# Another order of the last stages of a step in a fused pre-norm attention and ffn block

### Which function is being tuned?

```python
def block(x):                                  # _layernorm: no gain, eps 1e-5
    h = _layernorm(x)
    q = h @ Wq + bq                            # 512 -> 512
    kv = (h @ Wdown + bdown) @ Wup + bup       # 512 -> 128 -> 1024
    k, v = jnp.split(kv.reshape(B, T, 16, 64), 2, axis=-1)
    q, k = apply_rope(q.reshape(B, T, 16, 32)), apply_rope(k)
    att = _softmax(jnp.einsum('bthd,btgd->bthg', q, k) / jnp.sqrt(32.))
    x = x + jnp.einsum('bthg,btgd->bthd', att, v).reshape(B, T, 512) @ Wout + bout
    s = jnp.einsum('btd,dm->btm', _layernorm(x), Win) + bin_      # m = 64
    g = jnp.einsum('btmh,mh->btm', relu(s[..., None] * W1 + b1), W2) + b2   # h = 16
    return x + g @ Wout2 + bout2
```

### Which lines change?

TensorE runs both output products, then the W2 sums, the transposes, the head outputs, the ffn output, and then the next step's scores, whose waits stand ahead of the last matmul of the ffn output. VectorE adds x1 and takes the statistics of each tile at once, ahead of the low part of g, and the copy that stood between the statistics and their aggregation is gone. ScalarE normalises the next block and sums the one behind it ahead of the g copies, and copies the x2 transposes ahead of the exponentials and the latent between them.

```diff
@@ -113,7 +113,6 @@
         neg_mean = sb("neg_mean", [P, TILES])
         square_sum = sb("square_sum", [P, TILES])
-        wait_copy = sb("wait_copy", [P, TILES, 2])
         shift1 = sb("shift1", [P, TILES])
         rstd1 = sb("rstd1", [P, TILES])
@@ -203,7 +202,6 @@
         v_turned = sem("v_turned")
         v_ready = sem("v_ready")
-        scores_begun = sem("scores_begun")
         s_done = sem("s_done")
         s_maxed = sem("s_maxed")
@@ -545,15 +543,15 @@
                 nc.scalar.activation(rows, rows, ACT.Exp, scale=SCALE).then_inc(p_exped, 1)
-            def relus(b):
-                wait_block(act, g_done, TILES, b - 1)
-                wait_block(act, s_ready, 1, b)
-                for n in range(HALF_I):
+            def relus(b, half):
+                if half == 0:
+                    wait_block(act, g_done, TILES, b - 1)
+                    wait_block(act, s_ready, 1, b)
+                for n in range(HALF_I // 2 * half, HALF_I // 2 * half + HALF_I // 2):
                     last = nc.scalar.activation(h_ffn[:, n, :], s_ffn[:, :], ACT.Relu,
                                                 bias=b1_col[:, n:n + 1], scale=w1_col[:, n:n + 1])
-                    if n % (HALF_I // 2) == HALF_I // 2 - 1:
-                        last.then_inc(h_ready, 1)
+                last.then_inc(h_ready, 1)
             def ln2_apply(b, par):
@@ -610,14 +608,14 @@
                 if live(s - 3):
                     ln2_apply(s - 3, 1 - par)
+                    copy_hi(s - 3, x2T_done, x2T[HI], x2T_hi, BANK_OT)
                 if live(s - 1):
                     exps(s - 1, 0)
-                if live(s - 3):
-                    copy_hi(s - 3, x2T_done, x2T[HI], x2T_hi, BANK_OT)
+                if live(s):
+                    latent_hi(s)
                 if live(s - 1):
                     exps(s - 1, 1)
                 if live(s):
-                    latent_hi(s)
                     latent_v_hi(s)
                     latent_v_lo(s)
@@ -628,12 +626,14 @@
                 if live(s - 3):
                     ffn_input_biased(s - 3)
-                    relus(s - 3)
-                    g_high(s - 3)
+                    relus(s - 3, 0)
+                    relus(s - 3, 1)
                 if live(s + 1):
                     ln1_apply(s + 1, 1 - par)
                 if live(s + 2):
                     ln1_sums(s + 2, par)
+                if live(s - 3):
+                    g_high(s - 3)
                 if live(s + 1):
                     copy_hi(s + 1, xT_done, xT[HI], xT_hi, BANK_XT)
@@ -645,12 +645,14 @@
                 copy_hi(e, x2T_done, x2T[HI], x2T_hi, BANK_OT)
                 ffn_input_biased(e)
-                relus(e)
+                relus(e, 0)
+                relus(e, 1)
                 ln2_apply(f, f % 2)
                 copy_hi(f, x2T_done, x2T[HI], x2T_hi, BANK_OT)
                 g_high(e)
                 ffn_input_biased(f)
-                relus(f)
+                relus(f, 0)
+                relus(f, 1)
                 g_high(f)
@@ -677,15 +679,6 @@
                                             ALU.subtract).then_inc(ready, 1)
-            def ln_stats(b, tile_of, stats, bn_done, mean_var, var_ready):
-                for t in range(TILES):
-                    nc.vector.bn_stats(stats[:, t, :], tile_of(t)).then_inc(bn_done, 1)
-                wait_block(dve, bn_done, TILES, b)
-                nc.vector.tensor_copy(wait_copy[:, :, :], stats[:, :, 0:2])
-                for t in range(TILES):
-                    nc.vector.bn_aggr(mean_var[:, t, :], stats[:, t, :]).then_inc(var_ready, 1)
             def turn(b, done, col, bank, turned, tiles=range(TILES)):
@@ -763,10 +756,12 @@
                                         prob[:, t].rearrange("p (n o) g -> p n o g", o=2)).then_inc(p_turned, 1)
-            def g_low(b):
+            def g_low(b, s):
                 for t in range(TILES):
                     wait_half(g_hi, b, t)
+                    if t == 1 and live(s - 2):
+                        ln2_stats_done(s - 2)
                     rows = slice(M * t, M * t + M)
                     nc.vector.scalar_tensor_tensor(out=g_parts[M:2 * M, t, :], in0=ps[rows, BANK_OT + t, 0:P],
@@ -781,10 +776,16 @@
                                             ALU.add).then_inc(x1_ready, 1)
-            def ln2_stats(b):
-                wait_block(dve, x1_ready, TILES, b)
-                ln_stats(b, lambda t: x1[:, t, :], stats2, ln2_bn, mean_var2, ln2_var)
+                    wait_half(x1_ready, b, t)
+                    nc.vector.bn_stats(stats2[:, t, :], x1[:, t, :]).then_inc(ln2_bn, 1)
+            def ln2_stats_done(b):
+                wait_block(dve, ln2_bn, TILES, b)
+            def ln2_aggregate(b):
+                for t in range(TILES):
+                    nc.vector.bn_aggr(mean_var2[:, t, :], stats2[:, t, :]).then_inc(ln2_var, 1)
             def add_out(b, par):
@@ -832,12 +833,14 @@
                 if at(s, 1):
                     weights_low(W_Q, W_2)
-                if live(s - 3):
-                    g_low(s - 3)
                 if live(s - 2):
                     add_x1(s - 2, par)
+                if live(s - 3):
+                    g_low(s - 3, s)
+                elif live(s - 2):
+                    ln2_stats_done(s - 2)
                 if live(s - 2):
-                    ln2_stats(s - 2)
+                    ln2_aggregate(s - 2)
                 if live(s + 1):
                     split_lo(s + 1, xT_hi, xT[HI], xT[LO], xT_split, BANK_XT)
@@ -849,11 +852,12 @@
                 split_lo(e, x2T_hi, x2T[HI], x2T[LO], x2T_split, BANK_OT)
                 add_x1(f, f % 2)
-                ln2_stats(f)
+                ln2_stats_done(f)
+                ln2_aggregate(f)
                 split_lo(f, x2T_hi, x2T[HI], x2T[LO], x2T_split, BANK_OT)
-                g_low(e)
+                g_low(e, STEPS + 2)
                 add_out(e, e % 2)
-                g_low(f)
+                g_low(f, STEPS + 2)
                 add_out(f, f % 2)
@@ -886,12 +890,14 @@
                 transposes(xn, BANK_XT, xT_done)
-            def scores(b):
+            def scores_waits(b):
                 wait_block(pe, q_ready, 1, b)
                 wait_block(pe, kdiag_in, 16 * QUAD, b)
                 wait_bank(pe, *((x1_ready, TILES, b - 2), (q_turned, TILES, b))[isinstance(b, int) and b < 2:])
-                pe.sem_inc(scores_begun, 1)
+            def scores(b):
                 for t in range(TILES):
@@ -1007,13 +1013,15 @@
                     last.then_inc(o_done, 1)
-            def ffn_output(b, *bank_users):
+            def ffn_output(b, waits_of_next, *bank_users):
                 weights(b, W_2)
...
                 for t in range(TILES):
                     for w in (HI, LO):
+                        if waits_of_next and (t, w) == (TILES - 1, LO):
+                            waits_of_next()
                         last = nc.tensor.matmul(ps[:, BANK_OT + t, :], g_parts[:, t, :], w2o[w][:, :],
                                                 start=(w == HI), stop=(w == LO))
@@ -1026,6 +1034,7 @@
                 q_product(0, 1)
                 xT_transposes(1)
+                scores_waits(0)
             def step(s, par):
@@ -1046,16 +1055,17 @@
                 if live(s - 2):
                     out_product(s - 2, 0, (s_centered, TILES, s - 1))
+                    out_product(s - 2, 1, (s_centered, TILES, s - 1))
                 if live(s - 3):
                     hidden_sums(s - 3, (oT_split, 2, s - 2))
-                if live(s - 2):
-                    out_product(s - 2, 1, (s_centered, TILES, s - 1))
                 if live(s + 1):
                     xT_transposes(s + 1)
+                if live(s - 1):
+                    head_outputs(s - 1)
                 if live(s - 3):
-                    ffn_output(s - 3, (oT_split, 2, s - 2))
-                if live(s - 1):
-                    head_outputs(s - 1)
+                    ffn_output(s - 3, (lambda: scores_waits(s)) if live(s) else None, (oT_split, 2, s - 2))
+                elif live(s):
+                    scores_waits(s)
             def tail(e, f):
@@ -1067,9 +1077,9 @@
                 hidden_sums(e, (x2T_split, 2, f))
                 ffn_input(f, (s_ready, 1, e))
-                ffn_output(e, (x2T_split, 2, f))
+                ffn_output(e, None, (x2T_split, 2, f))
                 hidden_sums(f, (out_summed, TILES, e))
-                ffn_output(f, (out_summed, TILES, e))
+                ffn_output(f, None, (out_summed, TILES, e))
             pe.wait_ge(consts_set, 7)
```

### What does the profiler show before the change?

One profiled execution on the slowest core, in us unless ns is written; L12 is line 12 of the kernel. 1 busy time (PEld: TensorE's weight loads), 2 busy tenths in 40 slices (PEclk: granted clock), 3 DMA queues, 4 the chain that ended last, 5 costly groups with the idle time before them and its releaser, 6 DMA issues.

```text
span 907.0 us, 26620 instructions
## 1 busy us (share of the span) xinstructions
PE 853.2 (94%) x10752; PEld 718.9 (79%) x10752; DVE 758.4 (84%) x1165; ACT 530.7 (59%) x1096; POOL 541.2 (60%) x527
## 2 busy tenths in 40 slices
PE   4888999999999999999999999999999999999755
PEld 3667888788888888888888888888888888888644
DVE  4696888888888899888888988888899888888732
ACT  5634656476565656656565576565656756554443
POOL 3576655557665666666556757665566666566330
PEclk9998999999999999999999999999999999999976
DMA  8332323233322332333133233322332333222201
GB/s 249 101 83 77 102 58 88 82 98 102 104 63 76 104 95 86 97 104 86 53 104 104 81 96 100 104 63 76 104 98 84 96 104 92 55 75 76 66 24 47
DMA packets 36116, 80.65 MB, mean 89 GB/s; under 512 B 13424, under 2 KB 13936, under 8 KB 36080
## 3 DMA queue, kind: packets, MB, share of 16 engines
q1 hardware_dynamic: 36080, 80.13, 29.6%
HBM read 38.16 MB, written 16.78 MB: 61 GB/s over the span
## 4 chain that ended last, share of the span: by engine, by line
PE 90%; DVE 5%; ACT 2%; issue 1%; POOL 1%; DMA 0%; ACTq 0%; POOLq 0%
PE ps L992 21%; PE ps L932 19%; PE ps L879 10%; PE ps L976 9%; PE ps L957 7%; PE ps L1005 6%; PE ps L915 6%; PE ps L901 5%; PE ps L943 5%; PE ps L1017 3%; ACT h_ffn L553 0%; DMA x_tok<-in_L_attn_x_dram 0%; ACT xn L515 0%; DVE k_col L693 0%; ACT x_unread L530 0%
## 5 line engine op out<-in xcount | busy, mean ns | idle before, releaser
L400 POOL TENSOR_TENSOR k_col<-k_col,bk_col 128x1024 f32<-128x1024 f32 x32 | 77.3, 2415 | 116.7 <-DVE k_col L693 116.7
L553 ACT ACTIVATE h_ffn<-s_ffn,b_col,w_col 128x256 f32<-128x256 f32 x256 | 129.7, 589 | 2.9
L595 ACT ACTIVATE g_parts<-ps,b_col 64x128 fp32r<-64x128 f32 x64 | 23.3, 364 | 158.8 <-PE ps L957 158.0
L434 POOL TENSOR_TENSOR prob<-prob,p_rsum 128x512 f32<-128x512 f32 x64 | 66.8, 1065 | 73.7 <-DVE p_rsum L757 73.7
L515 ACT ACTIVATE out_tok<-x,shift,rstd 128x512 f32<-128x512 f32 x64 | 48.7, 808 | 67.6 <-POOL shift L394 67.6
L782 DVE TENSOR_TENSOR x<-ps,x_res 128x512 f32<-128x512 f32 x64 | 44.2, 691 | 41.2 <-PE ps L992 40.3
L400 POOL TENSOR_TENSOR v_col<-v_col,bv_col 128x1024 f32<-128x1024 f32 x32 | 77.4, 2420 | 0.0
L452 POOL TENSOR_TENSOR x1b<-x,bo_row 128x1024 f32<-128x1024 f32 x32 | 76.9, 2403 | 0.0
L444 POOL TENSOR_TENSOR x_res<-x_res,bo_row 128x1024 f32<-128x1024 f32 x32 | 76.6, 2394 | 0.0
L932 PE MATMUL ps<-wq_hi,xT_hi 128*128 128x512 f32 x256 | 76.2, 420 | 0.0
L400 POOL TENSOR_TENSOR q_col<-q_col,bq_col 128x1024 f32<-128x1024 f32 x32 | 76.1, 2378 | 0.1
(11 more groups left out here) (116 smaller groups left out, 2258.4 us busy)
## 6 DMA issues: line engine op xcount, KB each, us to landing
x_tok<-in_L_attn_x_dram SPq DMA_DIRECT2D x32, 512.0 KB, 4.0
k_diag<-k_col SPq DMA_DIRECT2D x128, 128.0 KB, 2.4
x_res<-in_L_attn_x_dram SPq DMA_DIRECT2D x32, 512.0 KB, 4.9
out_dram<-out_tok SPq DMA_DIRECT2D x32, 512.0 KB, 3.0
p_diag<-pT SPq DMA_DIRECT2D x256, 32.0 KB, 2.0
h_ffn<-in_L_attn_Wq_dram SPq DMA_DIRECT2D x1, 1024.0 KB, 8.7
stage<-in_L_attn_Wout_dram SPq DMA_DIRECT2D x1, 1024.0 KB, 6.6
x1b<-in_L_attn_Wup_dram SPq DMA_DIRECT2D x1, 512.0 KB, 6.0
```

The costliest lines, as they stand in the source:

```text
L400: nc.gpsimd.tensor_tensor(v, v, bias_col[:, :].unsqueeze(1).to_broadcast([P, TILES * 32, H]), ALU.add).then_inc(ready, 1)
L434: nc.gpsimd.tensor_tensor(prob[:, t], prob[:, t], p_rsum[:, t, :].unsqueeze(2).to_broadcast([P, QUAD * R, H]), ALU.mult).then_inc(p_ready, 1)
L553: last = nc.scalar.activation(h_ffn[:, n, :], s_ffn[:, :], ACT.Relu, bias=b1_col[:, n:n + 1], scale=w1_col[:, n:n + 1])
```

### What were the times without the change?

| | before |
|---|---|
| median of 3 runs | 906.88 us (906.8 to 908.85) |
| profiled execution: its time / its span | 908.86 us / 907.0 us |
| TensorE busy | 853.2 us, 94% |
| VectorE busy | 758.4 us, 84% |
| ScalarE busy | 530.7 us, 59% |
| GpSimd busy | 541.2 us, 60% |
| granted TensorE clock, mean | 0.976 |
| chain that ended last, by engine | PE 90%, DVE 5%, ACT 2%, issue 1%, POOL 1% |

### Did it help?

New time over old: 0.987, so faster.

The changed kernel takes 893.55 us (median of 4 executions, 893.07 to 896.98) against 907.45 us for the kernel before beside it: ratio 0.987, 95% interval 0.9848 to 0.9893. The forecast was 903.9 us, 900 to 909. The profiled execution took 896.98 us, with a span of 894.9 us.

What follows compares the result with a forecast made beforehand. TensorE was taken to bound the kernel between start and tail, chains through other engines the ends. Seams +2.8 - 2.4 - 1.3, start -0.9, tail -0.8 - 0.4 made -3.0 us from 906.9: 903.9 us, 80% for 900 to 909.

Steps and rivals of the forecast that it cites:

- TensorE bounds the kernel; taking the wait copy from VectorE saves nothing by itself.: Between start and tail: TensorE busy 94% of the span, so work taken from VectorE and ScalarE alone saves nothing there.
- a product's 2.80 us: Full steps: a product's cost behind another 128-row product, against 2.99 us behind the W2 sums.
- The seams: Full steps: shape change +2.8 us over 28 steps; waiting ahead of scores -2.4 us, x2T transposes -1.3 us over 14 each.
- the 0.20 us that was to come back from the seam between them: Old seam of narrow heads and scores, 0.20 us without the loop's turn, goes away, holding net shape-change cost at 0.10.
- The sum for the order: Whole kernel: 2.8 - 2.4 - 1.3 - 0.9 - 0.8 - 0.4 = -3.0 us from 906.9, so 903.9 us.
- The ends: Start: latent copies fit between the exponentials, -0.9 us; tail: statistic moved and wait copy gone, -0.8, similar chains 0.4 more.

### Why was the prediction wrong?

The forecast was 903.9 us and the kernel took 893.55, 1.3 to 1.5% less than before instead of 0.3%.

**Main cause.** Deleting the 16-byte tile wait_copy moved every tile allocated behind it down by 32 bytes, and TensorE's 512-column matmuls with such a tile as stationary operand then start every 229 ns instead of every 233. That is 0.27 us in a step of 26.1 us. With the tile moved to the end and nothing else changed, the kernel before has the new pace and takes 902.7 us instead of 907.2; the changed kernel with an unused tile in its place has the old pace, 26.15 us a step, and takes 904.25 instead of 893.6 to 896.5 us. With the new order the address is thus worth 7 to 9.5 us by the ratios and 8 to 11 by the medians, of 9 to 14 us in all; the order alone is worth the rest, about 0.25% by the ratio and 3.0 us by the medians. In the old order the same address was worth 4.5 us in the median, though its trace has 0.24 us a step. There the transposes ahead of the ffn take 0.98 or 1.02 us in every step against 0.87 in the changed kernel; what else keeps the two from adding up is open.

**"TensorE bounds the kernel; taking the wait copy from VectorE saves nothing by itself."** The first half holds: TensorE is 95% busy after. The second is the step that failed. With the copy gone and the addresses put back a step takes 26.15 us, so no gain of the instruction shows; but the tile that went with it set addresses, and the forecast took a product's 2.80 us as given where it became 2.75. The diff shows that the tile goes; what that does to the pace, nothing in the trace before shows.

**The seams: +0.10 us a step for one more change of matmul shape, against 0.17 in every second step ahead of the scores and 0.09 at the x2T transposes.** Near: net about -0.03 us a step was forecast, and with the old addresses the new order takes 26.15 us against 26.14. The kinds of cost and gain were right, one size was not. Each return from small pieces of the array to the whole of it costs 0.15 to 0.20 us in the stage that follows: the transposes behind the W2 sums went from 0.87 to 1.02 us, the ffn output behind the head outputs from 0.93 to 1.12, and the output product that no longer follows the W2 sums lost 0.19. That is 0.15 us a step and not 0.10. Head outputs and scores take 1.88 and 1.41 us as before, so the 0.20 us that was to come back from the seam between them did not. Against it stand 0.28 us in every second step, as forecast (0.26): the issue of 0.12 ahead of the scores, 0.07 in them, and 0.09 in the transposes ahead of the ffn. The Trainium skill, TensorEngine Tiling (Array Packing), Key Properties, says that changing the tiling mode drains TensorE; these rows agree.

**The sum for the order.** The kernel with the new order at the old addresses took 904.25 us, next to the 903.9 that were forecast. That is luck: the forecast had its gains in the steady steps and at the ends, and the trace has none in either; its gain lies at pauses that the forecast left out.

**The pauses.** The forecast put at nothing the pauses for issue of the kernel before, 0.92 and 2.03 us at 133 and 161 us and 0.92 us in the last step, though the chain shows them. With the time behind the second at a lower granted clock (0.62 and 0.81 in two stretches of 3 us) the first two made 4.6 us of the 12.7 in the profiled pair, and most of the 0.7 us of the last step is the third. They fall in or behind the scores, where head outputs and scores run back to back, 384 small instructions in 3.3 us, as a 16 KB packet of instructions comes in. With only the ffn output set between the two, in the kernel before, the trace has no pause over 0.04 us between 100 us and the last scores, and a steady step of 26.18 us. In both orders a pause stays near 77 us (3.08 us before, 1.84 after), where no ffn output runs yet and the two still follow one another. Other traces of the new order have 0.39 or 0.40 us at the loop's first turn, and one has 0.79 us in the last step, so the pauses are shorter there and not always gone. That it is TensorE's own instructions that come late is argued: the trace doesn't say which engine a packet is for. And with the ffn output between, the median fell by 0.5 us alone, so the 4.6 us are no constant cost of the kernel before. The Trainium skill, Runtime: NRT & Kernel Launch, Instruction fetch mechanics, says that instructions come in blocks of 16 KiB and that crossing into one is mostly hidden; the packets of 16384 bytes agree, and the 2.03 us here were not hidden.

**The ends: -0.9 us at the start, -1.2 in the tail.** Neither arrived. The forecast took the latent copies off the chain of the start, and half of the statistics and the wait copy off that of the tail. The first full step's scores begin at 106.09 us in both traces. In the start of the changed kernel the latent copy does lie between the two exponentials, but it is in the chain there:

```profile
...
36.45 0.52 ACT prob L544
36.97 0.36 ACT lat_hi L563
...
37.89 1.23 DVE p_sum L746
...
```

The sums of exponentials begin at 37.9 us, where they began at 36.8 us before. That they are later isn't shown to come from the order: with the old order and only the tile moved they begin at 38.3 us. In the tail the statistics after the last product are shorter as foreseen:

```profile
...
868.59 0.71 DVE stats L780
...
869.32 0.26 DVE mean_var L788 x2
...
```

From the end of the product to the aggregates it is 1.7 us instead of 2.4, but the last scores to the end take 65.1 us instead of 64.6. Two other things ate that up:

```profile
...
835.20 2.93 PE ps L949 x12
...
847.31 1.94 DMA p_diag<-pT
...
849.38 1.95 PE ps L1011 x64
...
```

The ffn input (L949) first waits 2.68 us for the low part of x2T, 1.67 us before; then it runs in part at the lower clock (0.70 granted from 834 to 837 us) and takes 2.93 us instead of 1.52. All five traces of the whole new order have that wait of 2.7 us, and with TensorE's order alone it is 1.87 us. Further on the head outputs (L1011) wait 0.83 us for p_diag's transfers, 0.19 to 0.93 us in the other traces with the heads ahead of the ffn output, against none in the kernel before and 0.39 us with the tile alone moved.

### What carries over to other kernels?

A diff that adds or deletes even a tiny SBUF tile changes the start of every tile behind it: list the addresses of the matmul operands before and after, and where an unchanged group of matmuls has a new duration in the trace, put an unused tile in and measure again before crediting the reordering. On a kernel that TensorE bounds, price a reordering by the returns from small matmuls to full-size ones, here 0.15 to 0.20 us each, and look in the chain for pauses where hundreds of small matmuls run without a large one between them.

### What did the runs show of the hardware?

- The start of the stationary operand in SBUF sets the pace of 512-column fp32r matmuls, at a granted clock of 1.00. For xT_hi at 98912, 98880 and 98944 bytes, the other stationary tiles shifted with it, the k, v and output products take 233, 229 and 227 ns a matmul, and the q products, whose own tile it is, 2.80, 2.75 to 2.77 and 2.74 to 2.77 us for 12. The latent product, with xT as moving operand, takes 1.61, 1.58 and 1.62 us for 12 matmuls of 256 columns at the same three places. The ffn input product kept 1.43 to 1.44 us when x2T, its moving operand, moved by 32 bytes. The three places of xT_hi are 96, 64 and 0 bytes past a multiple of 128; x2T_hi, worked out from the sizes of the tiles behind oT, went from 0 to 96, and to 32 with two unused tiles. So of the two products with a moving tile shifted, only the place at 64 was faster. The rule behind these numbers is open; only steps of 32 bytes were tried, and the weights were never moved.
- The effect follows the tile: with only oT and the tiles behind it moved, the output products alone went from 5.50 to 5.60 us.
- One pause of TensorE of 2.03 us at the loop's first turn was followed by a mean granted clock of 0.62 and 0.81 in the next two stretches of 3 us, and the first q product took 3.13 us instead of 2.80.
